# Turning the query hats by two transposing transfers per tile

## What was changed

The hats of heads 4 to 7 are written by ScalarE directly as float16 high halves from PSUM (`hh`), and VectorE takes their low halves from PSUM in four pieces of 128x128 (`hl`). The hats of heads 0 to 3 are written by VectorE as float32 rows (`qt`); ScalarE rounds them to `hh`, and GpSimd subtracts to give `hl`. The factor S_Q goes into the norm. SyncE then issues two transposing transfers of 128x1024 per tile, into `qh` and `ql`, three steps behind the transfers of the normalised tile. The transposes on TensorE, their PSUM bank and the copies from it go away. The halved correlation operand (`qcq`), which ScalarE and GpSimd shared, is now all ScalarE's, and GpSimd's subtraction stands after its work for the next tile's transfer. The last five tiles' hat transfers stand among the first key tiles' transfers.

```diff
...
@@ -302,9 +306,12 @@
         at_qs = cv.at
-        qs = cv.f32(2 * HD).rearrange("p (b n) -> p b n", b=2)
+        hh = cv.f16(2 * HD).rearrange("p (b n) -> p b n", b=2)
+        hl = cv.f16(2 * HD).rearrange("p (b n) -> p b n", b=2)
         at_qc = cv.at
-        cv.at += 2 * HD + 48
+        cv.at += H * MC
+        qt = cv.f32(2 * HW).rearrange("p (b n) -> p b n", b=2)
+        assert cv.at == at_qc + 2 * HD + 48
         at_qch = cv.at
...
@@ -533,6 +541,16 @@
                     sp.dma_start_transpose(out=xTl[:, k, :, :], in_=xhl[:, k, :]).then_inc(q_th[k], 16)
+                def query_hat_turn(i):
+                    k = i % 2
+                    sp.wait_ge(q_hat1, i + 1)
+                    sp.wait_ge(q_hat0, i + 1)
+                    sp.dma_start_transpose(out=qh[:, :, rows(i)], in_=hh[:, k, :]).then_inc(q_ht[k], 16)
+                    sp.wait_ge(q_hl1, i + 1)
+                    sp.wait_ge(q_hl0, i + 1)
+                    sp.dma_start_transpose(out=ql[:, :, rows(i)], in_=hl[:, k, :]).then_inc(q_ht[k], 16)
                 def load_routed():
@@ -558,6 +576,8 @@
                         load_routed_bias(routed[0])
+                    if 3 <= i < QT - 2:
+                        query_hat_turn(i - 3)
                 over_tiles(0, QT - 1, query_step)
@@ -573,10 +593,15 @@
                     if T == CB - 2:
+                        query_hat_turn(QT - 5)
                         query_turn(QT - 2, 1 - LASTQ)
+                        query_hat_turn(QT - 4)
                         query_turn(QT - 1, LASTQ)
+                        query_hat_turn(QT - 3)
                         key_turn(0)
+                        query_hat_turn(QT - 2)
                         key_turn(1)
+                        query_hat_turn(QT - 1)
                         sp.wait_ge(q_fc, QT)
@@ -643,11 +668,11 @@
                     variance_terms(chain(pool, q_part, i * 4), k, P, C_DENQ, 0.5 / QR_SCALE).then_inc(q_parts, 1)
-                def query_half_high(i, k):
-                    at = slice(HW, HD)
-                    pool.wait_ge(q_qch, 2 * i + 2)
-                    nc.gpsimd.tensor_tensor(by_head(qcq[:, k, at]), by_head(qch[:, k, at]), col(HALF).unsqueeze(2).to_broadcast([P, HH, D]),
-                                            ALU.mult).then_inc(q_qcq1, 1)
+                def query_hat_low(i, k):
+                    pool.wait_ge(q_hat0, i + 1)
+                    if i >= 2:
+                        pool.wait_ge(q_ht[k], hats_turned(i - 2))
+                    nc.gpsimd.tensor_tensor(hl[:, k, 0:HW], qt[:, k, :], hh[:, k, 0:HW], ALU.subtract).then_inc(q_hl0, 1)
                 def query_ratio(i, k):
@@ -765,12 +790,13 @@
                         query_ratio(i - 1, 1 - k)
-                        query_half_high(i - 1, 1 - k)
                     if has(i + 2):
...
                         key_low(i + 2 - QT)
+                    if has(i - 1):
+                        query_hat_low(i - 1, 1 - k)
                     if 3 <= i < 3 + CH:
@@ -798,9 +824,10 @@
                         query_ratio(QT - 1, LASTQ)
-                        query_half_high(QT - 1, LASTQ)
                     if there(T + 2):
                         key_low(T + 2)
+                    if T == 0:
+                        query_hat_low(QT - 1, LASTQ)
                     for b in ended(T - 4):
@@ -848,27 +875,15 @@
                     wait(pe, q_qcl, 2 * i + half - 3)
-                    if half == 1:
-                        wait(pe, q_hat1, i - 1)
                     if i == 0:
...
                     project(Q_PR[(2 * k + half) % 4], xTh[:, k], xTl[:, k], P, half).then_inc(q_proj, 1)
-                def query_turn_hat(i, k, half):
-                    pe.wait_ge((q_hat, q_hat1)[half], i + 1)
-                    wait(pe, q_trl, 2 * i + half)
-                    for n in range(HH):
-                        at = half * HW + n * D
-                        last = nc.tensor.transpose(TR[:, n * P:n * P + P], qs[:, k, at:at + D], ident[:, :])
-                    last.then_inc(q_tr, 1)
                 def query_correlate(i, k):
...
                     pe.wait_ge(q_qcq, i + 1)
-                    pe.wait_ge(q_qcq1, i + 1)
                     for h in range(H):
...
@@ -946,6 +958,9 @@
                     pe.wait_ge(k_ml, 2 * b + g + 1)
+                    if b == 0:
+                        pe.wait_ge(q_ht[0], hats_turned(QT - 1))
+                        pe.wait_ge(q_ht[1], hats_turned(QT - 2))
                     if g == 0:
@@ -1046,9 +1061,7 @@
                         query_correlate(i - 2, k)
-                    query_turn_hat(i - 1, 1 - k, 0)
                     query_proj(i, k, 1)
-                    query_turn_hat(i - 1, 1 - k, 1)
                     if i == 1:
...
@@ -1209,20 +1218,21 @@
                     act.wait_ge(q_ss, i + 1)
-                    nc.scalar.activation(nrm[:, k, :], ss[:, k, :], ACT.Sqrt).then_inc(q_nrm, 1)
-                def query_hat_out(i, k, half):
-                    act.wait_ge(q_tr, 2 * i + half + 1)
-                    nc.scalar.activation(qh[:, half * HH:half * HH + HH, rows(i)], by_head(TR[:, :]), ACT.Copy, scale=S_Q).then_inc(q_trc, 1)
+                    nc.scalar.activation(nrm[:, k, :], ss[:, k, :], ACT.Sqrt, scale=1.0 / S_Q ** 2).then_inc(q_nrm, 1)
                 def query_hats(i, k):
                     act.wait_ge(q_rc, i + 1)
-                    wait(act, q_tr, 2 * i - 2)
+                    if i >= 2:
+                        act.wait_ge(q_ht[k], hats_turned(i - 2))
                     bank = Q_PR[(2 * k + 1) % 4]
...
                         at, h = HW + n * D, HH + n
-                        last = nc.scalar.activation(qs[:, k, at:at + D], bank[:, n * D:n * D + D], ACT.Copy, scale=rc[:, k, h:h + 1])
+                        last = nc.scalar.activation(hh[:, k, at:at + D], bank[:, n * D:n * D + D], ACT.Copy, scale=rc[:, k, h:h + 1])
                     last.then_inc(q_hat1, 1)
+                def query_hat_high(i, k):
+                    act.wait_ge(q_hat, i + 1)
+                    nc.scalar.activation(hh[:, k, 0:HW], qt[:, k, :], ACT.Copy).then_inc(q_hat0, 1)
                 def query_q_high(i, k, half):
@@ -1231,9 +1241,8 @@
                 def query_half_high(i, k):
-                    at = slice(0, HW)
-                    act.wait_ge(q_qch, 2 * i + 1)
-                    nc.scalar.activation(qcq[:, k, at], qch[:, k, at], ACT.Copy, scale=0.5).then_inc(q_qcq, 1)
+                    act.wait_ge(q_qch, 2 * i + 2)
+                    nc.scalar.activation(qcq[:, k, :], qch[:, k, :], ACT.Copy, scale=0.5).then_inc(q_qcq, 1)
                 def key_deviation(T):
...
@@ -1424,9 +1436,8 @@
                     either(query_high, key_high, i + 2, k)
-                    query_hat_out(i - 1, 1 - k, 0)
+                    query_hat_high(i - 1, 1 - k)
                     query_half_high(i - 1, 1 - k)
-                    query_hat_out(i - 1, 1 - k, 1)
                     if i == 1:
...
@@ -1564,15 +1574,20 @@
                     dve.wait_ge(q_qch, 2 * i + 1)
-                    wait(dve, q_tr, 2 * i - 3)
-                    nc.vector.tensor_tensor(by_head(qs[:, k, 0:HW]), by_head(Q_PR[(2 * k) % 4][:, :]), spread(rc[:, k, 0:HH], P, HH),
+                    wait(dve, q_hl0, i - 1)
+                    nc.vector.tensor_tensor(by_head(qt[:, k, :]), by_head(Q_PR[(2 * k) % 4][:, :]), spread(rc[:, k, 0:HH], P, HH),
                                             ALU.mult).then_inc(q_hat, 1)
-                def query_hat_low(i, half):
-                    hs = slice(half * HH, half * HH + HH)
-                    dve.wait_ge(q_trc, 2 * i + half + 1)
-                    nc.vector.scalar_tensor_tensor(out=ql[:, hs, rows(i)], in0=by_head(TR[:, :]), scalar=S_Q, in1=qh[:, hs, rows(i)],
-                                                   op0=ALU.mult, op1=ALU.subtract).then_inc(q_trl, 1)
+                def query_hat_low(i, k):
+                    dve.wait_ge(q_hat1, i + 1)
+                    if i >= 2:
+                        dve.wait_ge(q_ht[k], hats_turned(i - 2))
+                    bank = Q_PR[(2 * k + 1) % 4]
+                    for n in range(HH):
+                        at, h = HW + n * D, HH + n
+                        last = nc.vector.scalar_tensor_tensor(out=hl[:, k, at:at + D], in0=bank[:, n * D:n * D + D], scalar=rc[:, k, h:h + 1],
+                                                              in1=hh[:, k, at:at + D], op0=ALU.mult, op1=ALU.subtract)
+                    last.then_inc(q_hl1, 1)
                 def query_q_low(i, k, half):
@@ -1630,6 +1645,8 @@
                     dve.wait_ge(k_khi, 2 * T + half + 1)
+                    if at_seam(T):
+                        dve.wait_ge(q_hl0, QT - 1 + T)
                     bank = K_PR[(2 * T + half) % 4]
@@ -1790,8 +1807,6 @@
                         either(query_affine, key_affine, i + 2, k)
-                    if has(i - 2):
-                        query_hat_low(i - 2, 1)
```

(28 more changed lines are left out.)

## The program it belongs to

```python
H, D = 8, 128
f_q, f_k, f_v = proj(q), proj(k), proj(v)          # layer norm, then @ w_in.T, by head
dots = einsum('hqnd,hqmd->hqnm', f_q, f_k)
cosine_sim = dots / (norm(f_q)[..., :, None] * norm(f_k)[..., None, :])
q_flat = (f_q - f_q.mean(-1, keepdims=True)).reshape(H, -1, D)
feat_corr = einsum('hnd,hne->hde', q_flat, q_flat) / q_flat.shape[1]
...
mixed = cw * cosine_sim + vw * cosine_sim * decorr_scale + ww * var_component
out = einsum('hqnm,hqmd->hqnd', mixed, f_v)
x = x + out @ w_out.T + b_out
x = x + layernorm(x) @ W[idx] + b[idx]
```

## The kernel as it stood

| what | value |
|---|---|
| median of 3 runs | 1657.95 us (1657.55 to 1658.76) |
| the profiled execution | 1660.57 us, span 1658.8 us |
| busy share of the span, TensorE / VectorE / ScalarE / GpSimd | 98% / 81% / 74% / 69% |
| chain that ended last, by engine | TensorE 87%, VectorE 5%, issue 2% |
| ScalarE L1216, high half from PSUM, mean of one in 100 to 300 us | 588 ns |
| VectorE L1574, low half from PSUM, mean of one in 100 to 300 us | 686 ns |
| VectorE L1636, the same operation on 128x128 in the key stage, mean | 340 ns; six in a row at 233.44 us took 1.63 us |
| transposing transfers on SyncE | 462, median 2.4 us from issue to landing |

### Its profile

How to read it: one execution, slowest core, us unless ns; L and a number is a source line. 1 busy time by engine, 2 the same in 40 slices (tenths; PEclk the granted TensorE clock), 3 DMA queues, 4 the chain that set the end, 5 groups by cost and what they waited for, 6 DMA issues and landing times.

```text
span 1658.8 us, 38674 instructions
## 1 busy us (share of the span) xinstructions
PE 1619.2 (98%) x11031; PEld 905.2 (55%) x11031; DVE 1347.5 (81%) x5383; ACT 1219.8 (74%) x3492; POOL 1140.1 (69%) x3048
## 2 busy tenths in 40 slices
PE   4998999999999999999999999999999999999999
PEld 2665545555555555555555555555555555544444
DVE  7997888897888888988988888888888888754444
ACT  5787767787888888888888888888888888632222
POOL 5777757877787777777877777778778778522121
PEclk9999999999999999999999999999999999999999
DMA  5532323333433333333334333333433333043333
GB/s 172 105 77 64 77 58 78 75 82 76 78 81 80 84 79 83 84 81 80 85 81 81 84 78 80 81 84 81 82 83 82 81 83 71 21 97 98 97 98 96
DMA packets 292068, 137.48 MB, mean 83 GB/s; under 512 B 255522, under 2 KB 256445, under 8 KB 291856
## 3 DMA queue, kind: packets, MB, share of 16 engines
q1 hardware_dynamic: 288108, 128.19, 35.1%
q10 hardware_dynamic: 3748, 6.82, 1.1%
HBM read 67.16 MB, written 6.55 MB: 44 GB/s over the span
## 4 chain that ended last, share of the span: by engine, by line
PE 87%; DVE 5%; issue 2%; POOL 2%; ACT 2%; DMA 2%; SPq 0%; POOLq 0%; ACTq 0%; DVEq 0%
PE bank L234 22%; PE bank L236 22%; PE bank L235 22%; PE bank L927 5%; PE bank L929 5%; PE bank L863 2%; PE bank L943 1%; DVE scratch L1636 1%; PE bank L973 1%; PE bank L982 1%; PE bank L974 1%; DMA scratch<-scratch 1%; DVE hb L248 1%; PE bank L956 1%; PE bank L958 1%
## 5 line engine op out<-in xcount | busy, mean ns | idle before, releaser
L234 PE MATMUL bank<-wh,scratch 128*128 128x512 f16 (+1 forms) x1656 | 629.4, 380 | 5.1 <-DVE scratch L1636 2.9
L236 PE MATMUL bank<-wh,scratch 128*128 128x512 f16 (+1 forms) x1656 | 629.0, 380 | 0.0
L235 PE MATMUL bank<-wl,scratch 128*128 128x512 f16 (+1 forms) x1656 | 628.9, 380 | 0.0
L1285 ACT ACTIVATE scratch<-bank,rc 128x128 f16<-128x128 f32 (+2 forms) x1456 | 396.2, 383 | 68.9 <-DVE rc L1628 44.4
L1636 DVE SCALAR_TENSOR_TENSOR scratch<-bank,rc,scratch 128x128 f16<-128x128 f32 (+2 forms) x1456 | 389.7, 340 | 43.1 <-ACT scratch L1285 43.1
L248 DVE BATCH_NORM_STATS2 hb<-bank 128x6 f32<-128x128 f32 (+1 forms) x1656 | 345.7, 277 | 13.1 <-PE bank L236 10.7
L236 PEld LDWEIGHTS bank<-wh,scratch 128*128 128x128 f16 (+1 forms) x1656 | 165.4, 100 | 193.3 <-issue 1.7
L234 PEld LDWEIGHTS bank<-wh,scratch 128*128 128x128 f16 (+1 forms) x1656 | 165.2, 100 | 160.2 <-DMA scratch<-scratch 8.2
L235 PEld LDWEIGHTS bank<-wl,scratch 128*128 128x128 f16 (+1 forms) x1656 | 165.4, 100 | 152.3 <-issue 2.3
L663 POOL TENSOR_TENSOR scratch<-xh,scratch 128x512 f16<-128x512 f32 (+1 forms) x182 | 210.5, 1157 | 19.6 <-ACT scratch L1261 19.6
L927 PE MATMUL bank<-scratch 128*128 128x132 f16 (+3 forms) x1616 | 204.5, 220 | 3.5 <-POOL scratch L685 2.4
(11 more groups left out here) (277 smaller groups left out, 2758.2 us busy)
## 6 DMA issues: line engine op xcount, KB each, us to landing
scratch<-in_ctx_dram SPq DMA_DIRECT2D x181, 256.0 KB, 2.9
scratch<-in_x_dram SPq DMA_DIRECT2D x50, 256.0 KB, 2.9
scratch<-scratch SPq DMA_TRANSPOSE x462, 2.4
out_dram<-scratch ACTq DMA_DIRECT2D x25, 256.0 KB, 2.3
qu<-in_L_xattn_w_in_dram SPq DMA_DIRECT2D x4, 512.0 KB, 7.6
qu<-in_L_xattn_w_out_dram SPq DMA_DIRECT2D x1, 2048.0 KB, 11.3
qu<-in_L_ffn_W_dram SPq DMA_DIRECT2D x1, 1024.0 KB
scratch<-scratch SPq DMA_DIRECT2D x24, 32.0 KB, 1.9
```

The lines of the kernel that those rows point to most:

```text
L234: nc.tensor.matmul(bank[0:n, :], hi, w_hi, start=start, stop=False, skip_group_check=True)
L235: nc.tensor.matmul(bank[0:n, :], hi, w_lo, start=False, stop=False, skip_group_check=True)
L236: return nc.tensor.matmul(bank[0:n, :], lo, w_hi, start=False, stop=stop, skip_group_check=True)
L1285: last = nc.scalar.activation(kh[0:n, k, h, 2:RC], bank[0:n, n_h * D:n_h * D + D], ACT.Copy, scale=rc[0:n, k, h:h + 1])
```

## On the chip

The edit saved 0.51% of the run time.

| what | before | after |
|---|---|---|
| median of 5 runs each | 1658.76 us (1657.55 to 1660.49) | 1649.73 us (1648.88 to 1651.15) |
| ratio, 95% interval | | 0.9949 (0.9939 to 0.9960) |
| span of the profiled execution | 1658.8 us | 1647.2 us |

A forecast was written before the change was run, and what follows sets the result against it. TensorE paced the query stage before; after, SyncE's queue would need 8.0 us a tile. Queue 9 to 11 us and seam 2 us, against -5 us in the tiles, made +8 us: 1665 us expected, range 1648 to 1677.

The forecast's parts named there:

- the queue: SyncE, query stage: wider transfers double their issue to 2.4 us each, 8.0 us a tile; 9 to 11 us over 18 tiles.
- the 5 us saved in the tiles: Query stage: almost nothing gained in most tiles, about 1.1 us back in each of four slow tiles, -5 us.
- most of TensorE's saved microsecond is not collected: Undisturbed query tiles: TensorE loses at most 1.0 us of 7.22, but almost nothing of it is gained in most tiles.
- The loop: VectorE's loop in a query tile, statistics through hats and low halves to statistics, adds up to about 7.2 us.
- the four slow tiles: Query tiles where ScalarE also halves the routed weights, 8.36 us each: they give back about 1.1 us each.
- The seam: Query to key tiles: the last hats stand before the key tiles' transfers, costing 2 us or so more.
- the strongest case on the other side: Transposing transfer's issue costs 1.2 us whatever its width, queue needs 5.6 us, only -5 us or little more stay: 1652 us.

## Review

### Why the prediction was wrong

The forecast was 1665 us, slower. The kernel went from 1658.76 to 1649.73 us, ratio 0.9949 (0.9939 to 0.9960).

**The main cause of the gain.** ScalarE and TensorE waited for each other. In the kernel before, ScalarE idled 1.0 us in each tile until TensorE had turned the second half of the hats. In four tiles another 1.3 us of ScalarE's work on the routed weights stood behind that wait and ahead of the square that the next hats need, and TensorE in turn idled 1.1 us for those hats (it was busy for 7.22 us of 8.36). The trace of the kernel before has the whole circle in its chain (start us, us, engine, operand, line):

```profile
143.36 0.60 ACT qu L1216
143.96 0.62 ACT qu L1364
...
145.14 0.21 ACT hb L1208
...
147.20 0.70 DVE scratch L1568
```

L1216 copies the turned hats, L1364 is the work on the routed weights, L1208 the square and L1568 the next hats on VectorE. TensorE's timeline then has its transposes, with the idle time before them at the end:

```profile
147.95 0.66 PE L863 MATMUL bank<-ident,scratch 128*128 128x128 f32 x4 [1.14 <-DVE scratch L1568]
```

The change takes TensorE out of the hats' path, and with it this wait: these four steps fell from 33.1 to 27.6 us together, 5.5 of the 8.3 us that the traces show up to the second key tile. Two runs hold this up. With nothing but the routed weights' work moved ahead of the wait, the kernel before took 1652.5 us, ratio 0.9967 (0.9955 to 0.9980), the four steps 28.5 us, and TensorE's waits for hats went from 5.7 to 1.2 us. With all eight transposes per tile put back into the changed kernel, but nobody waiting for them, the four steps still took 28.0 us and the kernel 1652.0 us, ratio 0.9965 (0.9953 to 0.9978). The gain is for the most part a wait removed, not TensorE's work saved; much of it was to be had without a transfer. The other 2.8 us are spread over the undisturbed tiles and the ends of the stage; how much of them comes from the shorter way by TensorE and how much from less work on VectorE (6.33 to 6.06 us a tile) was not separated.

**The step that failed: the queue.** The prediction took the issue of a transposing transfer to double with its columns, to 2.4 us, and SyncE's queue to need 8.0 us a tile, longer than a step. This term made the forecast slower. The traces show 1.23 and 1.25 us for 128x1024 where 128x512 takes 1.19 and 1.26. The queue was held for 5.8 us of about 7, and no undisturbed step waited for it. That a queue held longer than a step would have set the pace was right: with the same bytes in twice as many transfers the queue's round was 9.2 us, the kernel took 1691.3 us, ratio 1.020 (1.018 to 1.022), and ScalarE waited 49 us in all for hat transfers. The evidence for the failed step was thin when it was made: the transfers of the kernel before had one width only. A weak hint stood in its trace, on rows and not on columns: the last key tile's transfers, of 96 rows, were issued in 1.18 and 1.19 us, no faster than most of those of 128 rows.

Two more things were wrong in the same sum. The full queue was priced too low: the kernel with twice as many transfers had about the load that was assumed, 8.1 us a tile by the usual times of its issues, and took 8.8 us a step and 1691 us in all, above the stated range of 1648 to 1677. So a real doubling would probably have missed the forecast too, on the other side. And the 5 us saved in the tiles were taken off the queue's cost, although a queue that sets the pace leaves nothing of a saving behind it: in that kernel the four steps with the routed weights took 36.1 us. The terms as written give +6 to +8 us; +8 was carried on.

**Right in direction, with a size that was off: most of TensorE's saved microsecond is not collected.** An undisturbed tile went from 7.22 to 6.94 us, though TensorE's busy time fell by 1.0. The loop of statistics, square, sum, norm, inverse, hats, low halves on VectorE and ScalarE sets the step now; the transposes put back idle fitted into it, TensorE busy for 6.94 of 6.94 us. The gap that the moved low half left on VectorE is part of that loop: with VectorE's moments of a later tile moved into it the undisturbed steps took 6.6 us, with GpSimd as the next limit. The loop was put at about 7.2 us and measured 6.94, which is 1.9 us over seven tiles. The four low halves of 128x128 account for a part: put at 0.27 to 0.34 us each, they took 1.03 us together. No lengths were given for the loop's other parts, so the rest stays open. That TensorE sets the pace of an undisturbed tile of the kernel before was right only in part: it was busy for all of 7.22 us, but as many transposes of the same size fitted into 6.94 us where nobody waited for them.

**Right, and rather small: the four slow tiles,** in which ScalarE halves the routed weights. They were to give 1.1 us each, 4.4 us, and gave 5.5.

**The seam.** The last hats do stand in the way of rows that the next projection needs. The prediction put this before the key tiles' transfers and at 2 us or so; it came earlier, among the last query tiles, and the whole stretch from tile 22 to the second key tile lost 0.5 us. In the last steps the hats of tile 20 are issued before the rows of tile 23, and that step takes 9.6 us instead of 6.95. With the rows of the last two query tiles issued first the step was 6.95 us, but the kernel took 1649.4 us, ratio 0.9947 (0.9930 to 0.9963), no measurable gain: the profile shows 1.7 us lost in matmuls at half clock a little later, and then the wait for a load that starts after the last query tile.

**What nobody gained: the first eight tiles**, 58.3 us before and 58.0 after. The chain of the changed kernel lies there on GpSimd, as between 59 and 63 us:

```profile
59.20 1.27 POOL acc_q L659
60.46 1.11 POOL scratch L675
61.58 1.23 POOL qu L758
```

L659 is the running sum of rows, L675 the hats' subtraction that the change gave to GpSimd, and L758 the routed weights' subtraction, which stands in four of those steps. In these four the chain lay on TensorE before; they took 29.8 us then and 30.5 us now, on GpSimd. The other four went from 28.5 to 27.5 us, so the two nearly cancel. Without the queue term the sum said -5 us, 1652 us or a little less, which was given as the strongest case on the other side: the right direction, and short by 3 us, because what the undisturbed tiles and the four slow ones give back was put too low.

**Open.** Between the changed kernel (1649.7) and the one with idle transposes (1652.0) lie 2 us of medians, and the intervals of the ratios overlap. The steps of the profiled executions cannot show them, as the one with idle transposes was profiled in its fastest execution, 1649.6 us. Whether the clock's dips account for it was not tested.

### What to carry to other kernels

When work is taken off a busy engine, first follow the loop that remains, engine by engine in program order: it says what of the saving is collected, and the waits that end with the work may be worth more than the work. An engine that the profile shows as busy for the whole step need not be the one whose work sets it. A saving in a step counts only against what limits that step afterwards: do not add it to the price of a new limit. Look for independent work that stands behind a wait on the same engine; moving it ahead may give most of the gain for one changed line. And an issue time read at one size need not hold at another size: take both cases as possible with their own prices, and if the queue is near full, prefer few wide transfers.

### What the runs showed of the hardware

- A transposing transfer held SyncE's queue about as long with 128x1024 as with 128x512: 1.23 to 1.33 us in 43 of the 50 wide ones of the changed kernel, 1.19 to 1.33 us in 43 of the 50 narrow ones in the query stage of the kernel before. The other seven took 1.4 to 3.0 us and 1.7 to 2.3 us. What grows with the width is the time to landing, 2.4 us for 128x512 and 3.3 us for 128x1024 in the median. All of them carry float16. The Trainium skill, DMA: Bandwidth & Descriptors, section DMA Transpose (X-bar), allows the transposing transfer 2-byte types only (on the ucode-transpose path), which fits the hats being split into halves before they are turned; no run here tried another type.
- TensorE's granted clock fell from its upper level (2.4 GHz) to the lower (1.2 GHz) for 3.4 us, in some places 6.8 or 10.2 us, after the engine had stood idle: for 4.7 us before the stretch in the changed kernel's step of tile 23, for 3.2 us where the last query tiles' rows were issued first. Matmuls of 512 columns then follow each other in 0.43 us instead of 0.22. In the query stage and the first two key tiles the kernel before had none of these stretches, the changed one two, and the one with four hat transfers per tile eight, 37 us together. The idle time of 0.7 us in each undisturbed step of the changed kernel was followed by none. Idle time of 2.2 to 2.5 us at the start of the key stage was followed by one in four of six profiles (the one with four hat transfers aside), also in that of the kernel before with one order changed, so the second of the changed kernel's two stretches cannot be put down to the change. A late transfer is paid once as idle time and again in the matmuls behind it. In the changed kernel, behind the late rows of tile 23 (window, length, busy time and instructions of TensorE, its weight loads, VectorE, ScalarE and GpSimd, then the granted clock as a share of the upper level, the share of the transfer engines and GB/s):

```profile
196.00:199.50 3.50, 3.30 (x8) 1.20 (x9) 2.71 (x9) 3.46 (x11) 1.79 (x9) 0.51 0.71 141
```

- Four transposes of 128x128 float32 on TensorE took 0.43 and 0.45 us to the next matmul's start where nobody waited for them, and 0.49 and 0.65 us in the chain of the kernel before, the gap ahead of them included. Two such groups fitted into a step of 6.94 us in which TensorE was shown busy for 6.14 to 6.24 us, without making it longer; the ends of matmuls are modelled, so the two numbers need not add up to the tenth.
